# Loading q and k of a graph attention kernel by quarters, with the rows of a head group in the order of elements, then heads

### What is the reference?

```python
h = relu(layernorm(x))
q, k, v = split_heads(h @ Wq.T + bq), split_heads(h @ Wk.T + bk), split_heads(h @ Wv.T + bv)
scores = einsum('bhqd,bhkd->bhqk', q, k) / sqrt(32)
attn = softmax(where(adj == 0, -inf, scores))
x = x + merge_heads(einsum('bhqk,bhkd->bhqd', attn, v)) @ Wo.T + bo
h = relu(layernorm(x))
x = x + deg * (h @ Wi.T + b) + einsum('ij,bjo->bio', adj, h @ Wj.T)
```

### What does the change do?

The 128 rows of a group (4 heads of 32 elements) are stored in DRAM with the element as the outer and the head as the inner index; before, the head was the outer one. To that end the columns of the q and k weights are permuted as they are scaled to float16 in the setup, and the two biases are loaded in the same order. The tiles of q and k become one tile. A quarter's row of one element is then 4 heads of 2 KB each, side by side in DRAM and in the tile, and one DMA brings q and k of a quarter: 512 KB in 64 pieces of 8 KB, where there were two DMAs of 256 KB in pieces of 2 KB. The loads of group 0 are issued in steps 56 to 59 in place of 57 to 60. The very first loads, in the setup, are still made by halves and separately for q and k.

```diff
-QK_DMAS = 2 * 4
+QK_DMAS = 4
...
-LOAD_QK = (57, 58, 59, 60), (0, 1, 2, 3)
+LOAD_QK = (56, 57, 58, 59), (0, 1, 2, 3)
...
-                    "qk0": 16 * QK_DMAS * (1 if self.own else 2)}
+                    "qk0": 16 * QK_DMAS * (1 if self.own else 4)}
...
-        q_op = sb("q_op", [P, HEADS, N], F16)
-        k_op = sb("k_op", [P, HEADS, N], F16)
+        qk_op = sb("qk_op", [P, 2, HEADS, N], F16)
+        q_op, k_op = qk_op[:, 0, :, :], qk_op[:, 1, :, :]
...
+        def by_head(weights, c):
+            return weights[:, c, 0:2 * D].rearrange("p (b h d) -> p b h d", h=GH, d=DH)
+
+        def by_element(weights, c):
+            return weights[:, c, 0:2 * D].rearrange("p (b d h) -> p b h d", h=GH, d=DH)
...
-            def load_qk(r, g, done, rows, nodes=slice(0, N)):
-
-                for which, part, to in ((0, rows // 2, q_op), (1, rows % 2, k_op)):
-                    sp.dma_start(to[DH * rows:DH * rows + DH, GH * g:GH * g + GH, nodes],
-                                 qk_dram[which, part, g].rearrange("(h p) n -> p h n", p=DH)[:, :, nodes]
-                                 ).then_inc(done, 16)
+            def load_qk(r, g, done, rows):
+
+                q_part, k_part = rows // 2, 2 + rows % 2
+                parts = qk_dram.rearrange("w a g (p h) n -> (w a) g p h n", p=DH)[q_part:k_part + 1:k_part - q_part, g]
+                to = qk_op[DH * rows:DH * rows + DH, :, GH * g:GH * g + GH, :]
+                sp.dma_start(to, parts.rearrange("w p h n -> p w h n")).then_inc(done, 16)
+
+            def load_first_q_or_k(which, rows, nodes):
+                part = (rows // 2, rows % 2)[which]
+                sp.dma_start(qk_op[DH * rows:DH * rows + DH, which, 0:GH, nodes],
+                             qk_dram[which, part, 0].rearrange("(p h) n -> p h n", p=DH)[:, :, nodes]
+                             ).then_inc(SETUP.sems["qk0"], 16)
...
-                nc.scalar.activation(w16[:, 0, :, :], w_raw, ACT.Copy, scale=W_SCALE).then_inc(s_whi, 1)
+                for c in range(KC):
+                    nc.scalar.activation(by_element(w16[:, 0, :, :], c), by_head(w_raw, c), ACT.Copy, scale=W_SCALE)
+                nc.scalar.activation(w16[:, 0, :, WV:], w_raw[:, :, WV:], ACT.Copy, scale=W_SCALE).then_inc(s_whi, 1)
...
-                nc.vector.scalar_tensor_tensor(out=w16[:, 1, :, :], in0=w_raw, scalar=W_SCALE, in1=w16[:, 0, :, :],
-                                               op0=ALU.mult, op1=ALU.subtract).then_inc(s_wlo, 1)
+                for c in range(KC):
+                    for b in range(2 * D // P):
+                        nc.vector.scalar_tensor_tensor(
+                            out=by_element(w16[:, 1, :, :], c)[:, b], in0=by_head(w_raw, c)[:, b], scalar=W_SCALE,
+                            in1=by_element(w16[:, 0, :, :], c)[:, b], op0=ALU.mult, op1=ALU.subtract)
+                nc.vector.scalar_tensor_tensor(out=w16[:, 1, :, WV:], in0=w_raw[:, :, WV:], scalar=W_SCALE,
+                                               in1=w16[:, 0, :, WV:], op0=ALU.mult, op1=ALU.subtract).then_inc(s_wlo, 1)
```

More of the change, by code:

```diff
@@ L560, in a_round @@
                         for rows in range(4):
-                            load_qk(r, 0, r.sems["qk0"], rows, slice(0, N // 2))
+                            for which in range(2):
+                                load_first_q_or_k(which, rows, slice(0, N // 2))
                     for i in r.plan.piece_at(s, "a", 2):
@@ L568, in a_round @@
                     for rows in range(4):
-                        load_qk(r, 0, r.sems["qk0"], rows, slice(N // 2, N))
+                        for which in range(2):
+                            load_first_q_or_k(which, rows, slice(N // 2, N))
             sp.dma_start(ident32[:, :], ident).then_inc(s_ident, 16)
@@ L577, in _ @@
                 if t == 1:
-                    sp.dma_start(bias_qk[:, :, :], b_qk).then_inc(s_const, 16)
+                    sp.dma_start(bias_qk[:, :, :].rearrange("p w g -> p (w g)"),
+                                 b_qk.rearrange("(h d) w g -> d h (w g)", d=DH)).then_inc(s_const, 16)
                     for to, of in ((bias_v, b_v), (bias_o, b_o), (bias_msg, b_msg)):
```

### Where does the old version spend its time?

One profiled execution on the slowest core, in us unless ns is written; L12 is line 12 of the kernel. 1 busy time (PEld: TensorE's weight loads), 2 busy tenths in 40 slices (PEclk: granted clock), 3 DMA queues, 4 the chain that ended last, 5 costly groups with the idle time before them and its releaser, 6 DMA issues.

```text
span 1425.7 us, 33643 instructions
## 1 busy us (share of the span) xinstructions
PE 1277.0 (90%) x11840; PEld 871.2 (61%) x11840; DVE 1192.8 (84%) x2836; ACT 1086.9 (76%) x2034; POOL 912.4 (64%) x1333
## 2 busy tenths in 40 slices
PE   2478997999989998999989999899988999889996
PEld 2345664677656775567755776557755677556654
DVE  5469897898979888998879989798888988898873
ACT  3368886787868887788868878688877888788872
POOL 1235676776858667686767768586676866665572
PEclk9879999999999999999999999899999999999998
DMA  6685559645795648854496446955488544963351
GB/s 224 158 173 105 102 109 199 126 101 103 139 193 118 122 96 169 172 106 107 107 201 140 104 102 137 186 116 123 90 174 167 114 110 98 204 107 76 64 93 45
DMA packets 459655, 184.64 MB, mean 130 GB/s; under 512 B 360416, under 2 KB 442848, under 8 KB 459488
## 3 DMA queue, kind: packets, MB, share of 16 engines
q1 hardware_dynamic: 459488, 182.49, 63.3%
HBM read 64.95 MB, written 33.55 MB: 69 GB/s over the span
## 4 chain that ended last, share of the span: by engine, by line
PE 51%; POOL 17%; DVE 12%; DMA 9%; issue 8%; SPq 2%; ACT 2%; DVEq 0%; POOLq 0%; ACTq 0%
PE t_ps L620 13%; PE s_ps L609 10%; PE o_ps L642 8%; PE side_ps L746 7%; POOL probs L1126 6%; PE side_ps L695 5%; DMA h_t<-h 4%; DMA k_op<-qk_next 4%; DVE probs L945 3%; PE o_ps L648 2%; PE side_ps L721 2%; DVE probs L961 2%; DVE probs_t L952 2%; PE side_ps L706 1%; POOL h L378 1%
## 5 line engine op out<-in xcount | busy, mean ns | idle before, releaser
L945 DVE CUSTOM_DVE_ANT_0 probs<-s_ps,mask_add 128x1024 f32<-128x1024 f32 x512 | 625.1, 1221 | 145.6 <-PE s_ps L609 119.2
L801 ACT ACTIVATE probs<-probs,neg_max 128x1024 f32<-128x1024 f32 x512 | 590.2, 1153 | 166.9 <-DVE neg_max L945 164.2
L1126 POOL TENSOR_TENSOR probs<-probs 128x256 f16<-128x256 f32 x512 | 358.6, 701 | 373.9 <-DVE probs L961 373.9
L620 PEld LDWEIGHTS t_ps<-ident,probs 128*128 128x128 f32 x3072 | 366.8, 143 | 168.2 <-issue 57.0
L620 PE MATMUL t_ps<-ident,probs 128*128 128x128 f32 x3072 | 442.2, 278 | 28.2 <-ACT probs_t L807 11.3
L807 ACT COPY probs_t<-t_ps 128x512 f32<-128x512 f32 x512 | 295.8, 578 | 89.1 <-PE t_ps L620 80.7
L609 PE MATMUL s_ps<-k_op,q_op 128*128 128x512 f16 x1024 | 314.5, 390 | 39.5 <-DMA k_op<-qk_next 39.1
L952 DVE COPY probs_t<-t_ps 128x256 f32<-128x256 f32 x512 | 211.2, 413 | 1.8 <-PE t_ps L620 1.4
L642 PE MATMUL o_ps<-probs_t,v_op 128*32 128x256 f32 x3072 | 205.4, 385 | 6.6 <-DVE o L973 5.7
L961 DVE CAST probs<-probs 128x256 f16<-128x256 f32 x512 | 191.6, 374 | 1.2 <-DMA probs_t<-probs 1.1
L609 PEld LDWEIGHTS s_ps<-k_op,q_op 128*128 128x128 f16 x1024 | 86.6, 99 | 134.1 <-issue 54.1
(11 more groups left out here) (78 smaller groups left out, 1316.1 us busy)
## 6 DMA issues: line engine op xcount, KB each, us to landing
x_in<-in_x SPq DMA_DIRECT2D x64, 256.0 KB, 3.1
qk_next<-qk SPq DMA_DIRECT2D x64, 256.0 KB, 2.6
q_op<-qk_next SPq DMA_DIRECT2D x60, 256.0 KB, 4.7
k_op<-qk_next SPq DMA_DIRECT2D x60, 256.0 KB, 5.4
probs_t<-probs SPq DMA_TRANSPOSE x512, 2.5
out<-base SPq DMA_DIRECT2D x32, 256.0 KB, 2.4
v_next<-m SPq DMA_DIRECT2D x24, 256.0 KB, 2.5
v_op<-v_next SPq DMA_DIRECT2D x16, 384.0 KB, 5.0
```

Source lines behind the costliest of these rows:

```text
L620: mm = pe.transpose(t_ps[:, half, P * j:P * j + P], probs[:, buffer(u), P * k:P * k + P], ident32[:, :])
L801: nc.scalar.activation(at, at, ACT.Exp, bias=neg_max[:, u:u + 1], scale=-1.0, accum_out=row_sum[:, u:u + 1]).then_inc(r.sems["exp"], 1)
L945: nc.vector.tensor_tensor_reduce(out=probs[:, buffer(u), :], in0=s_ps[:, u % 2, :], in1=mask_add[:, 2 * qb + qt, :], scale=-1.0, scalar=3e ...
L1126: nc.gpsimd.tensor_tensor(probs16[:, u % 4, 1, :], probs[:, buffer(u), KT * P:N], probs16[:, u % 4, 0, :], ALU.subtract).then_inc(r.sems[" ...
```

### How fast was the old version?

| what | value |
|---|---|
| median of 3 runs | 1424.91 us |
| lowest and highest | 1424.85 and 1429.66 us |
| the profiled execution's own time | 1427.46 us |
| its span in the profile | 1425.7 us |
| TensorE matmuls busy | 1277.0 us (90%) |
| VectorE busy | 1192.8 us (84%) |
| ScalarE busy | 1086.9 us (76%) |
| GpSimd busy | 912.4 us (64%) |
| mean granted TensorE clock | 0.968 |
| DMA packets | 459655, 184.64 MB, mean 130 GB/s |
| loads of q, 256 KB each | 60, median 4.7 us from issue to landing |
| loads of k, 256 KB each | 60, median 5.4 us from issue to landing |
| share of k's loads in the chain that ended last | 4% |

### Faster or slower?

The edit cost 1.4% of the run time.

The changed kernel took 1446.43 us (median of 4 runs, 1441.07 to 1448.42) against 1424.88 us: 1.0138 times the time before, with a 95% interval from 1.0118 to 1.0158. That is about 20 us slower; the profiled execution has a span of 1446.6 us against 1425.7 us. The times of one kernel spread over 5 to 11 us from run to run, and a sum taken from one trace carries that.

What follows compares the result with a forecast made beforehand. It took TensorE's load waits at item boundaries as the cost: 21 us of idle plus up to 14 us of clock, less 15 us for another wait and 2 us setup, leaves about 18 us: 1407 us, 8 in 10 between 1392 and 1421.

Steps and rivals of the forecast that it cites:

- The wait for q and k: At seven item boundaries, TensorE's wait for the last quarter's load: about 3 us of idle removed at each, 21 us.
- The return of the clock: Behind the gap at each boundary, TensorE's granted clock may return: up to 2 us at each, 14 us.
- Another wait should take a part: At the boundaries, GpSimd's arrears and probability transposes sharing the busy DMA queue take back part of the gain: 15 us off.
- Fewer and longer pieces should make them land no later: Loads of q and k: same bytes in fewer, longer pieces land no later; no separate time given.
- The rival that the prediction named: 8 KB pieces spread badly; 512 KB land late or delay transposes: 1 us more per place, about 1440 us; slower by over 0.5%: 0.07.
- The saving of half a microsecond of queue per step: Folding q and k into one DMA gives back about half a microsecond of the queue in each of four steps.
- The setup: Before the first item, more and finer instructions for the weights: 2 us allowed as added time.

### Why was the prediction wrong?

The prediction said 1407 us; the kernel took 1446.43 us, and 1424.88 us before the change. It argued that an earlier start takes away TensorE's wait for the last quarter of q and k at the boundaries between items, that the clock comes back there, and that another wait takes a part of the gain.

**The wait for q and k: right.** It fell from 26.8 to 6.8 us outside the setup, against 21 us forecast as removed. The prediction shared the 26.8 us among eight waits; the trace has seven at the boundaries, 25.2 us in all, which fell to 2.7 us, and one of 1.6 us for the second group in the last item, which grew to 4.1 us.

**The return of the clock, up to 14 us: right at the boundary, and not kept.** Between unit 63 and unit 2 of the next item the mean granted clock rose from 0.79 to 1.00, the upper level of 2.4 GHz. But between units 2 and 8 it fell from 0.93 to 0.84, so that over both together it went only from 0.87 to 0.88.

**"Another wait should take a part, for which I take off 15 us": here the prediction failed, in size.** The whole gain was given back. From the end of unit 63 to that of unit 8 of the next item the kernel took 28.7 us before and 28.6 us after, though the first three units got 27.1 us shorter over the seven boundaries; 26.1 us of that came back in the six units behind them, against the 15 us taken off. The second group of q and k, 2 MB, can only be issued when the item before has made its last scores. As the mean of seven boundaries, its first load was issued 3.3 us after the mask of unit 63 before the change and 3.1 us after it in the changed kernel, and its last one landed 18.5 and 18.4 us later. The transpose of h for the next projection stands behind these loads in the queue; it landed 21.6 to 23.9 us after the first mask of the next item, where it had landed 19.5 to 22.9 us after it. While TensorE stood at the boundary before, these loads were already running; the idle time there cost little. Without it TensorE only came sooner to the wait for h, which grew from 26.3 to 44.3 us at the first projections. In the kernel with the transpose of h issued ahead of the load, leaving out half of the second group's bytes shortened the stretch from 29.0 to 24.9 us and the kernel by 23 us, from 1440.03 to 1416.98 us, which shows that the length of the stretch hangs on these transfers. The Trainium skill, page DMA: Bandwidth & Descriptors, section Queues, rings and completion order, says that on each DMA engine the descriptors of one issuing queue are consumed in ring order; the trace agrees, as in the kernel with the transpose first this h, issued behind the loads, landed 6.7 us after its issue and with half their bytes 3.4 us after it, as the mean of six boundaries.

**The main cause of the loss: a delay of the transpose of h ahead of the boundary, which the sum put at nothing.** The load of q and k is now one DMA of 512 KB, and it now goes out ahead of the transpose of h for the messages, which SyncE issues in the same step 56. Each half of this was undone alone. With the quarter cut into two DMAs again, pieces of 8 KB and start kept, the kernel took 1431.75 us, 1.0030 times the time before in place of 1.0138 times: about 15 of the 20 us are gone. With the single DMA kept but issued behind the transpose it took 1440.03 us, 1.0089 times: some 6 to 7 us are gone, though the 95% intervals of these two kernels just overlap. In the changed kernel the load is 0.6 us ahead of the transpose, which landed 5.2 us after its issue in place of 3.2 us, as the mean of seven; TensorE waited 1.1 to 2.4 us for it, where it had not waited before, and its clock fell at four of the seven boundaries. That is 15.6 us between units 56 and 60. With two DMAs they were 7.5 us, with the transpose first none. The other half of the 15 us lies behind the boundary: from unit 63 to unit 8 the kernel took 28.6 us with the single DMA and 27.5 us with two, which over seven boundaries is 8 us. That it falls there is read from one trace of each kernel; why is not shown.

**"Fewer and longer pieces should make them land no later": right for the pieces, wrong for the single DMA.** This stood without a number. The first load of the first group landed 5.0 us after its issue; the pair that it replaced landed 4.5 us after the first of them was issued, and a pair in pieces of 8 KB 4.7 us. Moving the start alone cost 0.20%, the single DMA at the old start 0.45% (3.3 us of it in the setup), and both together 1.38%. They come to more than their sum: neither alone brought TensorE's wait for h in this place above 2 us, and together they did. The rival that the prediction named had two parts. That pieces of 8 KB spread badly was wrong, as the kernel with two DMAs in such pieces shows; that the 512 KB land late and hold up the transposes was the right mechanism. It was priced at 1 us a place, against 2.2 us between units 56 and 60 as the mean of seven, and given little chance.

**The saving of half a microsecond of queue per step: no gain.** SyncE spends 0.6 us on one DMA where it spent 1.05 us on two, and no run turned that into time. With the transpose first and a single DMA, the loads of the first group went out within 5.8 us, where they took 8.5 us before, and 4.4 us were lost between units 60 and 63; that the one causes the other is not shown.

**The setup: 3.2 us against 2 us allowed.** The conversion of the weights in the new order ended at 20.7 us in place of 17.8 us, since ScalarE needs 4.2 us for three instructions where it needed 2.8 us for one, and VectorE 4.6 us for nine where it needed 3.4 us.

What stays open: why a single DMA of 512 KB lands 0.3 us later than two of 256 KB issued in the same place (5.0 against 4.7 us), and why the transpose of h issued behind it takes 0.8 us longer from its issue to its landing (5.23 against 4.45 us). A single DMA in pieces of 2 KB was not tried, nor two DMAs with the transpose first. With the transpose first, the kernel is still 6.7 us slower than with the old start (1440.03 against 1433.31 us), and the trace places this between units 60 and 63 and in the smaller gain left at the boundary, but no run took it apart.

### What carries over to other kernels?

Before you pay for removing a wait on a load, follow the next transfers of the same queue: where the stretch behind the wait is bound by bytes that cannot start earlier, as here, the wait only gives them a head start, and it comes back one stage later under another name. The test is cheap: take away half of the bytes of the later transfers and see whether the stretch shortens. When a large load moves by a step, list what else that step issues, and put small transfers that an engine waits for ahead of it; and where such transfers share the queue of a large load, try that load cut in two, for here the single DMA cost 15 us.

### What did the hardware show that was not expected?

A piece of 8192 B took an engine 647 ns and one of 2048 B 165 ns, so the time for a byte was nearly the same, as medians of the two traces. The Trainium skill, page DMA: Bandwidth & Descriptors, section Rules for kernel authors, advises to coalesce many small transfers into one and puts transfers under 64 KB down as mostly overhead; both DMAs here are larger than that, and the trace agrees in so far as merging them gained nothing.

The pieces of 2048 B of these loads, which write 32 partitions each, took 165 ns, while the pieces of 4096 B of the adjacency matrix, written to 128 partitions in the setup, took 159 ns: twice the bytes in the same time. The number of partitions alone does not explain it: the fastest tenth of these pieces of 2048 B took 84 ns or less, and in the kernel that leaves out half of the second group, whose loads of that group write 32 partitions in pieces of 4096 B, the fastest tenth took 159 ns or less and the median was 264 ns. What the slower pieces met is not shown.

A wait of 1.8 us of TensorE for the transpose of h ahead of the boundary left the granted clock at 1.00, and in the same place waits of 2.0 to 2.4 us were followed by a lower one. In the changed kernel the four boundaries with such waits lost 2.7 to 3.1 us each between units 56 and 60; the other three, with waits of 1.1 to 1.4 us, lost 1.1 to 1.6 us each. So a wait that was 0.9 us longer in the mean went with a loss that was 1.5 us larger.
